# A Mamba block with a gated FFN on one core: the projection stage's stores, issued in another order

## The chip, the cores and the metric

The kernel runs on one NeuronCore of a Trainium2 chip. The metric is the device time of one execution in microseconds. Three runs of the kernel before gave 6450.88, 6458.57 and 6459.31 us, so the median is 6458.57 us. The profiled execution is the one of 6459.31 us.

## The reference

The input is 4 sequences of 2048 tokens with 256 channels, all in float32. A layer norm feeds a Mamba block, whose own norm is followed by these steps (cut to what matters here):

```python
xz = xn @ W_in                              # 256 -> 2 x 512
xi, z = jnp.split(xz, 2, axis=-1)
u = jax.nn.silu(causal_conv4(xi) + conv_b)
x_dbl = u @ W_xproj                         # 512 -> 16 + 64 + 64
delta = jax.nn.softplus(dt_r @ W_dt + b_dt)
h = h * exp(delta * A) + (delta * u) * B    # a scan over the tokens, 512 x 64 states
y = (h . C + u * D) * silu(z)
out = residual + y @ W_out
```

Then come a second layer norm, an FFN with int32 weights scaled by 1/127 (silu(gate) * up, then down), and two residual additions.

## The kernel before, in words

The program has four stages, each a block of its own that ends with a barrier: `norm_stage`, `project_stage`, `scan_stage`, `output_stage`. They hand data over through scratch tensors in HBM. The change touches `project_stage` alone.

`project_stage` goes over the 8192 tokens in 16 tiles of 512 (TW = 512, NT = 16), four tiles to a sequence. `over_tiles` runs three sequences in a hardware loop whose body is four steps, and writes the last sequence out as four more steps. Step i of an engine is a fixed list, and the engines are ordered by semaphores only:

- TensorE (PE), step i: `front` of tile i+1 (x @ W_in, 32 matmul instructions, line 467), `back` of tile i (line 476 for dt, B and C, line 482 for delta), then `turn(i)` (line 497): it transposes the bf16 parts of delta*u and of B into `turn_bank`, two banks in turn.
- ScalarE (ACT), step i: `front` of tile i+1 (lines 530 and 535), the copies out of PSUM (lines 549 to 555), silu of u (line 542), the exponentials of softplus (lines 561 to 568), and last `take_turns(i)` (lines 577 and 583). `take_turns(i)` copies the transposed blocks out of `turn_bank` into the SBUF tiles `u_turn` and `b_turn`. These exist once, so line 573 waits until the stores of the previous step's content have landed: `act.wait_ge(turns_stored, i * 144 + 144)`. Nine stores of 16 make 144 per step, and 144 are given at the start, so `take_turns(i)` waits for the stores of step i-1.
- VectorE (DVE), step i: the rest of softplus of tile i (lines 623 to 631), the convolution of tile i+2 (`front`, lines 607 and 610), which needs ACT's copies of line 530 for tile i+2, and then `split(i)` (lines 641 to 647), which cuts delta and delta*u of tile i into bf16 parts.
- GpSimd (POOL), step i: delta*u (line 681), and the third parts (lines 683 to 689). Line 685 is the third part of delta and raises `d3_done`.
- SyncE (SP), step i, issues every store: `front_stores` of tile i+1 (`sz`, `u`: 1 MB each), `turn_stores(i)` (eight 512 KB stores into `u_rows`, line 438, and one into `b_rows`, line 440), and `back_stores(i)` (eight 512 KB stores into `delta_rows`, line 430, and 256 KB of C, line 431). All of them go through one hardware queue in the order of issue.

`turn_stores(i)` waits for the eleven copies of `take_turns(i)`, `back_stores(i)` for `d3_done` of tile i. `turns_stored` is read by ACT (line 573), `dparts_stored` by DVE before `split` of the next tile (line 640), `c_stored`, `u_stored` and `sz_stored` by ACT before the buffers are written again. In the texts, S(i) is the start of `take_turns(i)` on ACT, and D(i) the moment at which SP issues the first of the back stores of tile i.

Of the kernel before, what the change touches and what calls it, by code (L numbers as in the profile page):

```python
# [36 lines left out]
TW = 512  # L37
# [16 lines left out]
COMBOS = [(i, j) for j in range(3) for i in range(3) if i + j < 4]  # L54
# [258 lines left out]
def project_stage(nc, d, xnT):  # L313

    with ExitStack() as ctx:
        def sb(name, shape, dt=F32):
            return ctx.enter_context(nc.sbuf_tensor(name, shape, dt))

        def sem(name):
            return ctx.enter_context(nc.semaphore(name))  # L320
# [16 lines left out]
        c_out = sb("p_c_out", [P, 2, TW])  # L337
# [42 lines left out]
        c_stored = [sem("c_stored0"), sem("c_stored1")]  # L380
# [6 lines left out]
        def over_tiles(eng, step):  # L387

            def batch(b, last):
                for c in range(TPB):
                    def at(c):
                        if c < TPB:
                            return b * TPB + c, c, b
                        return None if last else ((b + 1) * TPB + (c - TPB), c - TPB, b + 1)
                    step(b * TPB + c, c, b, at(c + 1), at(c + 2))

            with eng.Fori(0, BATCH - 1) as b:
                batch(b, False)  # L400
            batch(BATCH - 1, True)

        @block.sync
        def _(sp):
            wx = d["W_xproj"].rearrange("(m p) n -> p m n", p=P)
            sp.dma_start(w_in[:, :, :], d["W_in"].rearrange("(k p) n -> p k n", p=P)).then_inc(weights, 16)
            sp.dma_start(w_x[:, :, 0:RANK], wx[:, :, 0:RANK]).then_inc(weights, 16)
            for r in range(4):
                at, frm = RANK + NS * r, RANK + NS * (r // 2)
                sp.dma_start(w_x[:, :, at:at + NS], wx[:, :, frm:frm + NS]).then_inc(weights, 16)  # L410
            sp.dma_start(w_dt[:, :], d["W_dt"]).then_inc(weights, 16)
            sp.dma_start(conv_w[:, :, :], d["conv_w"].rearrange("(m p) o k -> p m (o k)", p=P)).then_inc(weights, 16)
            sp.dma_start(conv_b[:, :], d["conv_b"].rearrange("(m p) -> p m", p=P),
                         allow_slow_non_contiguous=True).then_inc(weights, 16)
            sp.dma_start(b_dt[:, :], d["b_dt"].rearrange("(m p) -> p m", p=P),
                         allow_slow_non_contiguous=True).then_inc(weights, 16)

            def tile_of(dram, i):
                return dram.rearrange("(m p) t -> p m t", p=P)[:, :, bass.ds(i * TW, TW)]

            def front_stores(i, c, b):
                sp.wait_ge(in_read, i * 8 + 10)
                sp.dma_start(tile_of(d["sz"], i), sz[:, :, :]).then_inc(sz_stored, 16)
                sp.wait_ge(u_ready, i * 4 + 8)
                sp.dma_start(tile_of(d["u"], i), u[:, c % 2]).then_inc(u_stored[c % 2], 16)

            def back_stores(i, c, b):
                sp.wait_ge(d3_done, i + 2)
                for k, (_, j) in reversed(list(enumerate(COMBOS))):
                    sp.dma_start(tile_of(d["delta_rows"][k], i), dparts[:, j]).then_inc(dparts_stored, 16)  # L430
                sp.dma_start(d["C"][:, bass.ds(i * TW, TW)], c_out[:, c % 2, :]).then_inc(c_stored[c % 2], 16)

            def turn_stores(i):

                rows = bass.ds(i * TW, TW)
                sp.wait_ge(turn_read, i * 11 + 22)
                for k, (_, j) in enumerate(COMBOS):
                    sp.dma_start(d["u_rows"][rows, k, :].rearrange("(s p) q -> p s q", p=P),
                                 u_turn[:, j, :, :]).then_inc(turns_stored, 16)
                sp.dma_start(d["b_rows"][rows].rearrange("(s p) c n -> p s c n", p=P),  # L440
                             b_turn[:, :, :, :]).then_inc(turns_stored, 16)

            def step(i, c, b, ahead1, ahead2):
                if ahead1:
                    front_stores(*ahead1)
                turn_stores(i)
                back_stores(i, c, b)

            front_stores(0, 0, 0)
            over_tiles(sp, step)  # L450
            turn_stores(NT)
            for s in range(2):
                sp.wait_ge(u_stored[s], 16 * (NT // 2 + 1))
                sp.wait_ge(c_stored[s], 16 * (NT // 2 + 1))
            sp.wait_ge(sz_stored, 16 * (NT + 1))
            sp.wait_ge(dparts_stored, 16 * NCB * (NT + 1))
            sp.wait_ge(turns_stored, 144 * (NT + 2))
# [847 lines left out]
```

## Time and profile before

| what | value |
|---|---|
| median of three runs | 6458.57 us |
| profiled execution | 6459.31 us |
| its span | 6457.5 us (1.8 us lie around it) |
| busy over the span | PE 93%, DVE 85%, ACT 52%, POOL 33% |
| DMA queue of SP and its like (q1) | 438.77 MB, 25.6% of 16 engines' span |
| first turn stores of `project_stage` issued | 228.36 us |
| last turn stores issued | 959.85 us |
| first issue of `scan_stage` | 975.65 us |

The program's busy shares are those of the long scan, which fills the span from about 1000 to 5800 us. `project_stage` is the stretch from about 160 to 975 us; what stands at other places of the span says nothing about the lines that the diff touches. In the rows below a time in the first column is counted from the span's start, a bracket is the idle time of the engine ahead of the row with what ended it, and a row without a bracket followed its predecessor on the engine at once.

### The profile page before, as it was taken

To read this page: it belongs to the slowest core of one execution; us is meant where nothing else is said; L and a number is where in the kernel's file an instruction comes from. 1 tells how busy PE (TensorE), PEld (TensorE's weight loads), DVE (VectorE), ACT (ScalarE), POOL (GpSimd) and SP (SyncE) were. 2 spreads that over 40 slices of the span, in tenths; PEclk is the share of its full clock that TensorE was granted. 3 is DMA by queue.
4 is the path that set the end of the run, shared out by engine and by line. 5 is a ranking of instruction groups with operands and counts; after the bars stand their busy time and mean duration, and the time that the engine had idled before them with its cause. 6 is when DMAs were issued, how large, how long until landed. Compare 5 with 4: busy or idle time off the path is not lost. (4 is left out here: it accounts for less than half of the span.)

```text
span 6457.5 us, 156329 instructions
## 1 busy us (share of the span) xinstructions
PE 5991.9 (93%) x46272; PEld 3514.8 (54%) x46304; DVE 5512.5 (85%) x3489; ACT 3333.9 (52%) x7459; POOL 2099.4 (33%) x6848
## 2 busy tenths in 40 slices
PE   2787757999999999999999999999999999988999
PEld 1333324555555555555555555555555555546666
DVE  8566667999999999999999999999999999974443
ACT  1556654555555555555555555555555555541111
POOL 4233334333333333333333333333333333320000
PEclk9887778999999999999999999999999999999999
DMA  4476772111111111111111111111111111123331
GB/s 148 166 239 226 246 258 51 38 37 34 38 36 35 38 36 35 37 36 35 37 36 36 38 35 36 38 35 37 38 34 38 37 34 38 36 58 120 104 104 62
DMA packets 1133185, 452.03 MB, mean 70 GB/s; under 512 B 762608, under 2 KB 1088944, under 8 KB 1132736
## 3 DMA queue, kind: packets, MB, share of 16 engines
q1 hardware_dynamic: 1121456, 438.77, 25.6%
q10 hardware_dynamic: 11664, 12.52, 0.6%
q8 instruction: 26, 0.43, 0.0%
q14 instruction: 39, 0.32, 0.0%
HBM read 229.72 MB, written 221.77 MB: 70 GB/s over the span
## 5 line engine op out<-in xcount | busy, mean ns | idle before, releaser
L917 DVE TENSOR_TENSOR_SCAN s_h<-s_decay,s_ubank 128x1024 f32<-128x1024 f32 x2048 | 4572.2, 2274 | 206.6 <-ACT s_ubank L891 138.0
L876 ACT ACTIVATE s_decay<-s_abank 128x512 f32<-128x512 f32 x4096 | 2223.3, 596 | 1443.3 <-PE s_abank L827 1438.9
L849 PE MATMUL s_ubank<-s_x,s_w 128*128 128x128 bf16 x16384 | 2123.7, 309 | 0.1
L812 PE MATMUL s_ybank<-s_h,s_window 128*16 128x256 f32 x16448 | 1953.7, 603 | 1.8 <-DVE s_h L917 1.8
L849 PEld LDWEIGHTS s_ubank<-s_x,s_w 128*128 128x128 bf16 x16384 | 1715.7, 129 | 73.8 <-DVE s_h L917 0.4
L827 PE MATMUL s_abank<-s_x,s_a 128*128 128x256 bf16 x8192 | 1340.3, 280 | 55.5 <-DMA s_w<-scratch_b_rows 55.5
L952 POOL TENSOR_TENSOR s_carry<-s_decay,s_h 128x32 f32<-128x32 f32 x2016 | 592.2, 294 | 2297.6 <-ACT s_decay L876 2252.4
L827 PEld LDWEIGHTS s_abank<-s_x,s_a 128*128 128x128 bf16 x8192 | 708.2, 108 | 902.9 <-issue 709.0
L812 PEld LDWEIGHTS s_ybank<-s_h,s_window 128*16 128x16 f32 x16448 | 408.5, 104 | 820.0 <-issue 817.3
L957 POOL TENSOR_TENSOR s_seed<-s_carry,s_first 128x32 f32<-128x32 f32 x2048 | 518.2, 253 | 699.6 <-ACT s_first L885 559.2
L959 POOL TENSOR_TENSOR s_decay<-s_none 128x32 f32<-128x32 f32 x2048 | 510.0, 249 | 0.3
L891 ACT ACTIVATE s_ubank<-s_seed 128x32 f32<-128x32 f32 x2048 | 415.2, 203 | 136.8 <-PE s_ubank L849 2.4
L885 ACT ACTIVATE s_first<-s_firstbank 128x256 f32<-128x256 f32 x256 | 98.6, 385 | 450.6 <-PE s_firstbank L838 450.6
L1131 PE MATMUL o_gu<-o_xparts,o_wgu 128*128 128x512 bf16 x1120 | 250.9, 379 | 24.0 <-DVE o_hid L1234 22.2
L1175 ACT ACTIVATE o_sg<-o_gu 128x512 f32<-128x512 f32 x96 | 57.4, 598 | 410.1 <-PE o_gu L1131 409.3
L497 PE MATMUL p_turn<-p_ident,p_uparts 128*128 128x128 bf16 x816 | 96.9, 308 | 159.6 <-POOL p_b_parts L689 74.2
L467 PE MATMUL p_in<-xnT,p_w_in 128*128 (+1 forms) x512 | 228.1, 602 | 15.7 <-DMA p_b_dt<-in_b_dt 12.8
L1131 PEld LDWEIGHTS o_gu<-o_xparts,o_wgu 128*128 128x128 bf16 x1152 | 111.0, 98 | 159.2 <-DVE o_hid L1234 33.0
L497 PEld LDWEIGHTS p_turn<-p_ident,p_uparts 128*128 128x128 bf16 x816 | 79.0, 141 | 197.8 <-issue 119.6
L1141 PE MATMUL o_ob<-o_wd,o_hid 128*128 128x256 f32 x768 | 170.0, 381 | 10.6 <-DVE o_hid L1234 10.6
L467 PEld LDWEIGHTS p_in<-xnT,p_w_in 128*128 128x128 f32 x512 | 97.1, 193 | 136.0 <-issue 111.4
L476 PE MATMUL p_bk<-p_u,p_w_x 128*128 128x512 f32 (+1 forms) x384 | 170.7, 597 | 0.0
(121 smaller groups left out, 3019.2 us busy)
## 6 DMA issues: line engine op xcount, KB each, us to landing
scratch_u_rows<-p_u_turn SPq DMA_DIRECT2D x136, 512.0 KB, 5.7
scratch_delta_rows<-p_dparts SPq DMA_DIRECT2D x128, 512.0 KB, 5.7
s_x<-scratch_delta_rows SPq DMA_DIRECT2D x1024, 64.0 KB, 3.5
s_x<-scratch_u_rows SPq DMA_DIRECT2D x2048, 32.0 KB, 1.7
scratch_y<-s_y SPq DMA_DIRECT2D x1036, 16.0 KB, 1.4
scratch_sz<-p_sz SPq DMA_DIRECT2D x16, 1024.0 KB, 6.7
scratch_u<-p_u SPq DMA_DIRECT2D x16, 1024.0 KB, 8.2
s_w<-scratch_b_rows SPq DMA_DIRECT2D x256, 64.0 KB, 2.4
```

The source lines that it names most:

```text
L467: last = nc.tensor.matmul(in_bank[:, m % 2, :], w_in[:, k, m * P:(m + 1) * P], xnT[:, k, bass.ds(i * TW, TW)], start=(k == 0), stop=(k == ...
L497: last = nc.tensor.transpose(turn_bank[:, g % 2, n * P:(n + 1) * P], src, ident[:, :])
L812: last = nc.tensor.matmul(y_bank[32 * ct:32 * ct + WIN, 0:PAIRS], window[:, s, t * WIN:(t + 1) * WIN], H[s][:, :, t], start=(tt == 0), sto ...
L827: last = nc.tensor.matmul(a_bank[:, b, jj], a_w[:, half, j, :], x1[:, g, :, half, j, s * T:(s + 1) * T], start=True, stop=True)
L849: last = nc.tensor.matmul(dst.rearrange("p q t -> p t q"), w2[:, g, 4 * s + e, :], x2[:, s, :, e, q:q + 16], start=True, stop=True)
L876: nc.scalar.activation(decay[:, k % RING, 16 * b:16 * b + 16, :], a_bank[:, b].rearrange("p j r t -> p (j r) t"), ACT.Exp).then_inc(exp_do ...
L891: nc.scalar.activation(u_bank[:, k % 2, :, 0], seed[:, k % CPS, :], ACT.Identity).then_inc(seeded, 1)
L917: nc.vector.tensor_tensor_scan(H[s][:, PT * k:PT * k + PT, :].rearrange("p q t -> p (q t)"), decay[:, k % RING].rearrange("p q t -> p (q t)"),
L952: nc.gpsimd.tensor_tensor(carry[:, k % CPS, :], decay[:, k % RING, :, 0], before, ALU.mult).then_inc(carried, 1)
L957: nc.gpsimd.tensor_tensor(seed[:, k % CPS, :], carry[:, k % CPS, :], first[:, s, PT * k:PT * k + PT], ALU.add).then_inc(carried, 1)
L959: nc.gpsimd.tensor_tensor(decay[:, k % RING, :, 0], none[:, :], none[:, :], ALU.mult).then_inc(carried, 1)
L1131: last = nc.tensor.matmul(gu[:, m % 2, r, :], wgu[:, r, kk, m * P:(m + 1) * P], xparts[:, part, kk, :], start=(n == 0), stop=(n == 3 * KD ...
```

## The change

In SP's list for a step, the back stores now stand ahead of the turn stores. Inside `back_stores` the store of C is issued first and the eight `delta_rows` stores run upwards over `COMBOS` instead of downwards. No other engine's list changes, and the same number of stores with the same bytes is issued.

```diff
             def back_stores(i, c, b):
                 sp.wait_ge(d3_done, i + 2)
-                for k, (_, j) in reversed(list(enumerate(COMBOS))):
+                sp.dma_start(d["C"][:, bass.ds(i * TW, TW)], c_out[:, c % 2, :]).then_inc(c_stored[c % 2], 16)
+                for k, (_, j) in enumerate(COMBOS):
                     sp.dma_start(tile_of(d["delta_rows"][k], i), dparts[:, j]).then_inc(dparts_stored, 16)
-                sp.dma_start(d["C"][:, bass.ds(i * TW, TW)], c_out[:, c % 2, :]).then_inc(c_stored[c % 2], 16)
...
             def step(i, c, b, ahead1, ahead2):
                 if ahead1:
                     front_stores(*ahead1)
+                back_stores(i, c, b)
                 turn_stores(i)
-                back_stores(i, c, b)
```

The first place is a step of the last sequence, tile 13, on SP. `waits` names the semaphore: `d3_done` is raised by POOL's line 685, `turn_read` by ACT's `take_turns`, `in_read` and `u_ready` by ACT for the next tile. Before:

```order
L423 DMA scratch_sz<-p_sz 128x4x512 [waits in_read]
L425 DMA scratch_u<-p_u 128x4x512 [waits u_ready]
L438 DMA scratch_u_rows<-p_u_turn 128x4x512 [waits turn_read]
L438 DMA scratch_u_rows<-p_u_turn 128x4x512 x7
L440 DMA scratch_b_rows<-p_b_turn 128x4x512
L430 DMA scratch_delta_rows<-p_dparts 128x4x512 [waits d3_done]
L430 DMA scratch_delta_rows<-p_dparts 128x4x512 x7
L431 DMA scratch_C<-p_c_out 128x512
```

The same step of the changed kernel on SP:

```order
L423 DMA scratch_sz<-p_sz 128x4x512 [waits in_read]
L425 DMA scratch_u<-p_u 128x4x512 [waits u_ready]
L429 DMA scratch_C<-p_c_out 128x512 [waits d3_done]
L431 DMA scratch_delta_rows<-p_dparts 128x4x512 x8
L438 DMA scratch_u_rows<-p_u_turn 128x4x512 [waits turn_read]
L438 DMA scratch_u_rows<-p_u_turn 128x4x512 x7
L440 DMA scratch_b_rows<-p_b_turn 128x4x512
```

The nine turn stores (lines 438 and 440) moved behind the wait for `d3_done` and behind the nine back stores.

The second place is SP's end of the stage, from tile 15 on, which has no front stores. Before:

```order
L438 DMA scratch_u_rows<-p_u_turn 128x4x512 [waits turn_read]
L438 DMA scratch_u_rows<-p_u_turn 128x4x512 x7
L440 DMA scratch_b_rows<-p_b_turn 128x4x512
L430 DMA scratch_delta_rows<-p_dparts 128x4x512 [waits d3_done]
L430 DMA scratch_delta_rows<-p_dparts 128x4x512 x7
L431 DMA scratch_C<-p_c_out 128x512
L438 DMA scratch_u_rows<-p_u_turn 128x4x512 [waits turn_read]
L438 DMA scratch_u_rows<-p_u_turn 128x4x512 x7
L440 DMA scratch_b_rows<-p_b_turn 128x4x512
```

The same place of the changed kernel on SP:

```order
L429 DMA scratch_C<-p_c_out 128x512 [waits d3_done]
L431 DMA scratch_delta_rows<-p_dparts 128x4x512 x8
L438 DMA scratch_u_rows<-p_u_turn 128x4x512 [waits turn_read]
L438 DMA scratch_u_rows<-p_u_turn 128x4x512 x7
L440 DMA scratch_b_rows<-p_b_turn 128x4x512
L438 DMA scratch_u_rows<-p_u_turn 128x4x512 [waits turn_read]
L438 DMA scratch_u_rows<-p_u_turn 128x4x512 x7
L440 DMA scratch_b_rows<-p_b_turn 128x4x512
```

The back stores of tile 15 moved ahead of its turn stores; the additional `turn_stores(16)` stays last, and now follows `turn_stores(15)` directly.

## Rows read from the trace of the kernel before

**Rows 1.** Busy time by stretch: columns are engines, then PEclk, DMA share, GB/s.

```profile
228.00:898.00 670.00, 522.56 (x1739) 240.13 (x1738) 462.96 (x407) 407.88 (x507) 236.52 (x71) 0.79 0.69 236
```

**Rows 2.** Timeline of SP over one step: start, length, instruction, number.

```profile
611.17 8.91 SPq L438 DMA_DIRECT2D scratch_u_rows<-p_u_turn  x8
620.26 1.22 SPq L440 DMA_DIRECT2D scratch_b_rows<-p_b_turn  x1
636.75 8.92 SPq L430 DMA_DIRECT2D scratch_delta_rows<-p_dparts  x8
645.84 1.22 SPq L431 DMA_DIRECT2D scratch_C<-p_c_out  x1
647.34 1.02 SPq L423 DMA_DIRECT2D scratch_sz<-p_sz  x1
```

**Rows 3.** Timeline of ACT, DVE and POOL over the same step.

```profile
602.42 1.92 ACT L577 ACTIVATE p_u_turn<-p_turn 128x1024 bf16<-128x1024 bf16 x2
...
611.67 0.73 DVE L607 TENSOR_SCALAR p_acc<-p_xi,p_conv_w 128x512 f32<-128x512 f32 x1 [4.14 <-ACT p_xi L530]
...
625.55 0.43 DVE L657 CAST p_b_parts<-p_b_in 128x512 bf16<-128x512 f32 x1
...
631.61 4.98 POOL L685 TENSOR_TENSOR p_dparts<-p_w,p_dparts 128x2048 bf16<-128x2048 f32 x1 [3.49 <-DVE p_dparts L647]
...
650.03 1.92 ACT L577 ACTIVATE p_u_turn<-p_turn 128x1024 bf16<-128x1024 bf16 x2
```

**Rows 4.** Timeline of the first step, ACT, PE and SP.

```profile
219.61 1.92 ACT L577 ACTIVATE p_u_turn<-p_turn 128x1024 bf16<-128x1024 bf16 x2
...
220.67 1.95 PE L497 MATMUL p_turn<-p_ident,p_uparts 128*128 128x128 bf16 x16 [8.27 <-ACT p_u_turn L577]
...
254.14 8.97 SPq L430 DMA_DIRECT2D scratch_delta_rows<-p_dparts  x8
```

**Rows 5.** Timeline of SP near the stage's end.

```profile
897.56 8.92 SPq L438 DMA_DIRECT2D scratch_u_rows<-p_u_turn  x8
906.53 1.37 SPq L440 DMA_DIRECT2D scratch_b_rows<-p_b_turn  x1
909.58 10.19 SPq L430 DMA_DIRECT2D scratch_delta_rows<-p_dparts  x8
919.82 1.36 SPq L431 DMA_DIRECT2D scratch_C<-p_c_out  x1
```

**Rows 6.** DMA from 897 to 927 us: 40 slices, then packets; last, C's landing.

```profile
GB/s 0 8 337 336 335 343 325 356 328 350 329 348 329 345 339 344 336 350 320 352 326 355 329 352 329 350 328 348 326 340 344 330 351 343 345 347 355 324 3 0
DMA packets 9120, 9.18 MB, mean 306 GB/s; under 512 B 288, under 2 KB 8992, under 8 KB 9120
...
scratch_C<-p_c_out SPq DMA_DIRECT2D x1, 256.0 KB, 6.1
```

**Rows 7.** SP's last store and its wait for it: us in total, times, longest.

```profile
968.84 1.32 SPq L440 DMA_DIRECT2D scratch_b_rows<-p_b_turn  x1
...
SPq L457 <- DMA scratch_b_rows<-p_b_turn: 4.8, 1, 4.8
```

**Rows 8.** Timeline of ACT and DVE in the last steps.

```profile
888.97 1.92 ACT L577 ACTIVATE p_u_turn<-p_turn 128x1024 bf16<-128x1024 bf16 x2
...
895.80 3.15 DVE L657 CAST p_b_parts<-p_b_in 128x512 bf16<-128x512 f32 x1 [1.73 <-PE p_turn L497]
...
951.55 1.94 ACT L577 ACTIVATE p_u_turn<-p_turn 128x1024 bf16<-128x1024 bf16 x2 [23.07 <-PE p_turn L497]
```

**Rows 9.** Busy time by stretch, with PEclk ahead of the last two columns.

```profile
609.00:610.00 1.00, 1.00 (x5) 0.52 (x4) 0.00 (x0) 1.00 (x3) 1.00 (x1) 1.00 0.00 0
...
941.00:950.00 9.00, 0.00 (x0) 0.00 (x0) 4.29 (x3) 0.00 (x0) 5.51 (x3) 0.50 1.02 340
...
957.00:958.00 1.00, 0.70 (x11) 0.53 (x12) 0.00 (x0) 1.00 (x2) 0.00 (x0) 1.00 0.06 23
```

**Rows 10.** The 16 stores of C, line 431: from issue to landing.

```profile
DMA to landing us min/median/max: 5.4/5.5/7.2
```

## The prediction

> **What bounds the kernel now.** I read the page's slices first. They show that the stage with the changed lines ends near 975 us and that the scan behind it is bound by its own engines, so only the stretch up to 975 us can move. The busy times by stretch come second. In the steady part of the stage no engine is full and the DMA engines are busy 0.69 of the time at 236 GB/s [rows 1]. The stage is thus a cycle of waits, and the question is which wait closes it. Third came the timeline of one step. ACT starts `take_turns` at 602.42 and again at 650.03, and the second row has no bracket [rows 3]: ACT came to it straight from its own exponentials and did not wait for the turn stores. From the first such start at 219.61 [rows 4] to the fifteenth at 888.97 [rows 8] there are 669.36 us in 14 steps, 47.8 us each. This cycle runs through ACT and PE; the stores lie beside it.
>
> Fourth came SP's timeline [rows 2]. After the copies SP issues the nine turn stores from 611.17 to 621.48, waits for POOL's line 685, and issues the back stores from 636.75. The turn stores move 9 x 512 KB = 4.72 MB. At the 340 GB/s that the queue moves when it is full [rows 6] that is 13.9 us. Some 1.4 us go to the start and the last landing (worked out below from a longer burst), so they have landed at about 626.5. ACT needs that at 650.03, so the turn stores have 23.5 us to spare.
>
> **What the change moves.** No store is added or dropped. For a step, the nine turn stores now stand behind SP's wait for `d3_done` of the same tile and behind C and eight delta stores. Their condition has been met long before, so in the step shown they would be issued not at 611.17 but right after the back stores, which start at 636.75. All 18 then form one burst of 9.18 MB in one queue. The trace holds such a burst. From 897.56 SP issues nine turn stores, and before the queue is drained the nine back stores follow, C last [rows 5]. The queue stays full at about 340 GB/s [rows 6], and C lands 6.1 us after its issue at 919.82, at 925.92. The burst takes 925.92 - 897.56 = 28.4 us from first issue to last landing, 1.4 more than 9.18 MB / 340 GB/s = 27.0. The bytes are the same in the changed kernel, with C first and `b_rows` last.
>
> In the step shown the turn stores would therefore land at 636.75 + 28.4 = 665.1, and ACT wants to start `take_turns` at 650.03. The spare 23.5 us become a lack of 15.1 us. What is queued behind ACT's waiting instruction is the remaining copies, then `front` of the tile after next (line 530). For that DVE's convolution waits (the bracket of 4.14 us at 611.67 [rows 3]), for the convolution `split`, for `split` POOL's line 685, and for this the back stores. That closes a new cycle: back stores, turn stores landed, `take_turns`, convolution, `split`, line 685, back stores.
>
> **Length of the new cycle.** From S to D the trace has 636.75 - 602.42 = 34.33 us in the step shown [rows 2, 3], and 254.14 - 219.61 = 34.53 us in the first step, where PE had stood idle for 8.27 us ahead of the transposes [rows 4]. In the changed kernel PE will have waited longer still, so I take 34.4, between the two. The burst is 28.4 us. From landing to the release of a waiting engine I take 0.1: SP's last store, issued at 968.84, ended its issue at 970.16, and SP's wait for it took 4.8 us, to 974.96, which is 6.1 us after the issue, the same figure as C's landing [rows 6, 7]. The sum is 34.4 + 28.4 + 0.1 = 62.9 us a step. ACT and PE alone could do a step in 47.8, so the new cycle decides.
>
> **The sum.** S(0) does not move, since `take_turns(0)` waits for nothing. S(14) lies 14 x 62.9 = 880.6 us behind it instead of 669.36: +211.2 us. The last two steps have no convolution ahead of `split`. There DVE starts `split` after the transposes, and SP issued the first back store at 909.58 [rows 5], 20.6 us after 888.97. In that step the cast of line 657 took 3.15 us at 895.80, because POOL's delta*u ran beside it [rows 8]; without it the cast takes 0.43 [rows 3]. In the changed kernel delta*u is done while ACT waits, so D comes 20.6 - 2.7 = 17.9 us after S. With 28.4 + 0.1 a step takes 46.4 us, two take 92.8, and before they took 951.55 - 888.97 = 62.6 [rows 8]: +30.2 us. From S(16) to the end of the stage nothing changes. Together +241.4 us on the profiled execution's 6459.31 (its span of 6457.5 and the 1.8 around it): 6700.7, taken as 6701. The median of the runs is 6458.57, 0.7 lower, which is nothing beside the range.
>
> **Edits costed at nothing.** C first and the deltas in rising order: DVE and ACT wait for all nine together by count and a step later, and C's 256 KB are in the burst anyway. The front stores of the next tile are issued behind the burst and not behind the back stores alone. ACT needs `sz` landed before line 535 writes it again, some 15 us after S; 1 MB at 340 GB/s behind the burst lands about 3 us after S. If that cover were gone, a step would cost those 3 us more. The back stores gain nothing: they waited for `d3_done` before and still do.
>
> **What is not seen in the trace.** A step in which ACT waits 15 us for a DMA does not occur before. Its release could cost nothing or up to 1 us more than the 0.1, which is 14 us over the stage. The burst could gain from C's place (0.3 us) or be stretched by SP's slower issue, seen as 10.19 us for eight instead of 8.92 [rows 2, 5], though the queue stayed full meanwhile. S to D could be 34.3 or 35.0. The step is then between 62.3 and 64.0, and the sum between 6692 and 6718.
>
> **Rivals.**
> First, a cold TensorE. ACT's wait leaves PE idle for some 19 us in each step, and the convolution hangs on four outputs of line 467 at 1.7 us each at full clock. If these ran at the half level, S to D would grow by up to 6.9 us in the 14 steps that have them, 97 us in all: 6798. Against it: after the idle stretch from 941 to 950, at granted 0.50 (1.2 GHz), the clock was back at 1.00 (2.4 GHz) by 957 to 958, 5.5 us after S(16) at 951.55 [rows 8, 9]. In the steady step it is 1.00 at 609, 6.6 us after S [rows 9], and PE's `front` starts only about then. So the transposes of `take_turns` run cold in both kernels and warm the clock for `front`. The Trainium skill (TensorE: Matmul & The Clock Gate, HAM oscillation — how this bites in real kernels) says that a loop whose matmuls wait for a DMA in every round falls back to half clock each time; by it this rival would be the forecast. The rows agree that the clock falls, and show that what runs at the half level is the transposes. Chance 0.05.
>
> Second, the queue is not first in, first out. The front stores (2 MB) stand right behind the turn stores, and if the engines shared their time, the last turn store would land up to 2 MB / 340 GB/s = 6.2 us later: 16 x 6.2 = 99, so 6800. Against it: C, issued at 645.84 with `sz` behind it at 647.34 [rows 2], lands after 5.5 us in the median [rows 10], sooner than the 6.1 of the C with nothing behind it [rows 6]. Chance 0.05.
>
> Third, the other side: the wait moves but does not bind. The place is ACT's line 573, and the price is zero: 6459. It decides if the burst lands within 650.03 - 636.75 = 13.3 us of D, which less 1.4 us asks for 9.18 MB in 11.9 us, 771 GB/s; no slice of the burst is above 356 [rows 6]. That the stage as a whole is DMA-bound, so that the order of stores would not matter, falls too, since the engines are busy 0.69 [rows 1]. Nothing becomes faster by it, as ACT, PE, DVE and POOL keep their lists. Chance 0.02.
>
> Fourth, a smaller loss: `split` starts earlier than I think once ACT waits, because DVE and POOL have less beside them. For the convolution this can't come before ACT's copies; a whole 3 us a step would give 16 x 3 = 48 less, 6653. Chance 0.05.
>
> **How the numbers follow.** The forecast has 0.83 and its own range is 6692 to 6718. The rivals on both sides have 0.17. The range reaches a little to either side for what I can't see, 6680 to 6732, and leaves out the rivals. Within 0.2% of 6459 is 13 us, about what a measurement of this kernel can tell from no change. Only the third rival lies there, 0.02; faster has 0.01 for what I have not thought of; slower has 0.97.
>
> **What would show it.** Right: in the profile after, ACT's first copy of `take_turns` has a bracket of about 15 us, released by the DMA of `b_rows`; SP issues C, eight delta, eight `u_rows` and `b_rows` without a gap; the starts of `take_turns` lie 62.9 us apart; D lies 34.4 behind S; the DMA share of the steady stage falls from 0.69 to about 0.69 x 47.8 / 62.9 = 0.52; and the scan keeps its length. Wrong: a first xi copy more than 9.3 us behind S (the first rival), `b_rows` landing later than 28.4 us after D (the second), no bracket at `take_turns` (the third), a D nearer to S than 34 us (the fourth).

## The result, and the profile after

The changed kernel takes 6700.26 us in the median of four runs (6699.3 to 6700.79); the kernel before, with one run more than the three above, 6458.94. The ratio is 1.0377, with a 95% interval from 1.0358 to 1.0394: slower by 241 us. The forecast was 6701, with a range from 6680 to 6732.

The profiled execution of after took 6696.66 us, with a span of 6694.9. First the timeline of ACT and PE around the start of `take_turns` in one step. A bracket is the idle time ahead of the row, and what ended it.

```profile
659.13 1.94 ACT L577 ACTIVATE p_u_turn<-p_turn 128x1024 bf16<-128x1024 bf16 x2 [15.07 <-DMA scratch_b_rows<-p_b_turn]
660.21 1.95 PE L497 MATMUL p_turn<-p_ident,p_uparts 128*128 128x128 bf16 x16 [18.78 <-ACT p_u_turn L577]
```

In [rows 3] the same row of ACT at 650.03 had no bracket. Now ACT stands idle for 15.07 us, and what releases it is the landing of the last turn store. PE waits behind it. SP's timeline shows why that store is late (start, length, instruction, number):

```profile
630.56 0.34 SPq L429 DMA_DIRECT2D scratch_C<-p_c_out  x1
631.07 9.02 SPq L431 DMA_DIRECT2D scratch_delta_rows<-p_dparts  x8
640.36 11.02 SPq L438 DMA_DIRECT2D scratch_u_rows<-p_u_turn  x8
651.56 1.21 SPq L440 DMA_DIRECT2D scratch_b_rows<-p_b_turn  x1
653.06 1.13 SPq L423 DMA_DIRECT2D scratch_sz<-p_sz  x1
...
693.72 0.34 SPq L429 DMA_DIRECT2D scratch_C<-p_c_out  x1
```

All 18 stores follow one another without a wait, as against the two groups of [rows 2]. From 630.56 to ACT's release at 659.13 there are 28.57 us; the forecast had 28.4 for the burst and 0.1 for the release. From S at 659.13 to the next D at 693.72 there are 34.59 us; the forecast had 34.4. Between them stands the chain that the forecast named:

```profile
668.71 0.60 ACT L530 ACTIVATE p_xi<-p_in 128x512 f32<-128x512 f32 x1
669.44 0.49 DVE L607 TENSOR_SCALAR p_acc<-p_xi,p_conv_w 128x512 f32<-128x512 f32 x1 [20.36 <-ACT p_xi L530]
...
688.71 4.98 POOL L685 TENSOR_TENSOR p_dparts<-p_w,p_dparts 128x2048 bf16<-128x2048 f32 x1 [3.49 <-DVE p_dparts L647]
```

DVE's convolution waits 20.36 us for ACT's first copy of xi, and line 685 ends at 693.69, just ahead of D.

The waits of the stage, in total (engine, line, what it waited for: us, times, longest), ACT's first and then SP's:

```profile
ACT p_u_turn L577 <- DMA scratch_b_rows<-p_b_turn: 268.7, 16, 38.1
```

```profile
SPq L429 <- POOL p_dparts L685: 582.8, 16, 45.3
SPq L438 <- ACT p_b_turn L583: 14.2, 1, 14.2
```

ACT's wait exists in all 16 steps that could have it. SP now waits almost only for `d3_done`; the condition of the turn stores costs it time once, at the very end.

The busy times over the steady part of the stage, to be read beside [rows 1] (PEclk, DMA share and GB/s are the last three figures):

```profile
228.00:1105.00 877.00, 510.55 (x1719) 234.32 (x1718) 458.04 (x404) 404.70 (x499) 235.56 (x70) 0.73 0.53 180
```

About the same work stands in 877 us instead of 670: PE is busy for 511 us (523 before), DVE for 458 (463), ACT for 405 (408). The engines wait longer. The DMA share falls from 0.69 to 0.53 with the same bytes, so the queue did not become a bound by being full either.

Where the 237.4 us between the two spans (6694.9 and 6457.5) lie is counted from four marks in the two traces. S(0) lies at 216.49 instead of 219.61, so the norm stage and the start were 3.1 us shorter in this execution (over all the traces here S(0) lies between 216.49 and 219.61). From S(0) to the first issue of the scan stage (1216.02, before 975.65) there are 999.53 us instead of 756.04: +243.5. The scan stage and the output stage were shorter by 1.4 and 1.5 us. The whole loss is in the stage that the diff touches.

### The profile page after: what moved, and what is told of

Its sections match the earlier page's. It is cut to its first block and busy times, and to the rows that moved or that the text cites. A ratio compares the mean times of both kernels' runs of the same rounds, so it can differ in the third digit from the quotient of the medians.

```text
span 6694.9 us, 156361 instructions
## 1 busy us (share of the span) xinstructions
PE 5983.9 (89%) x46304; PEld 3510.4 (52%) x46304; DVE 5502.8 (82%) x3489; ACT 3327.8 (50%) x7459; POOL 2090.2 (31%) x6848
## 5 line engine op out<-in xcount | busy, mean ns | idle before, releaser
L607 DVE TENSOR_SCALAR p_acc<-p_xi,p_conv_w 128x512 f32<-128x512 f32 x64 | 31.4, 491 | 335.8 <-ACT p_xi L530 335.8
L577 ACT ACTIVATE p_u_turn<-p_turn 128x1024 bf16<-128x1024 bf16 x102 | 98.8, 1021 | 275.9 <-DMA scratch_b_rows<-p_b_turn 268.7
```

## The experiments

The theory at this point: the time is the wait of `take_turns` for the turn stores, which is as long as the queue needs for the bytes that stand ahead of them, from D on. Rivals: (A) the new order inside `back_stores`, C first, has a part in it; (B) the joined burst of 9.2 MB costs the time by itself, through the queue, the memory or a colder TensorE; (C) being tied to `d3_done` is what costs, and the bytes ahead do not matter; (D) the stores or DVE bound a step of the kernel before, and not ACT and PE.

**The order inside `back_stores` alone.** Against the kernel before:

```diff
-                for k, (_, j) in reversed(list(enumerate(COMBOS))):
+                for at, (k, (_, j)) in enumerate([(NCB - 1, COMBOS[-1])] + list(enumerate(COMBOS))[:-1]):
                     sp.dma_start(tile_of(d["delta_rows"][k], i), dparts[:, j]).then_inc(dparts_stored, 16)
+                    if at == 0:
+                        sp.dma_start(d["C"][:, bass.ds(i * TW, TW)], c_out[:, c % 2, :]).then_inc(c_stored[c % 2], 16)
-                sp.dma_start(d["C"][:, bass.ds(i * TW, TW)], c_out[:, c % 2, :]).then_inc(c_stored[c % 2], 16)
```

> Turn stores stay ahead of the back stores as before; only the order inside back_stores changes (one delta store, then C, then the other deltas upwards). Theory (the time is the landing of the turn stores behind the back stores): nothing changes, 6459 us within 13, starts of take_turns 47.8 us apart, ACT without a DMA wait there. Rival A (C's early place or the rising order of the deltas costs part of the 241 us): clearly over 6472.

Measured: 6455.65 us beside 6455.44, ratio 1.0001 (0.9991 to 1.0011). The first copies of `take_turns` in step 0 and step 14, from ACT's timeline:

```profile
218.90 1.92 ACT L578 ACTIVATE p_u_turn<-p_turn 128x1024 bf16<-128x1024 bf16 x2
...
887.65 1.92 ACT L578 ACTIVATE p_u_turn<-p_turn 128x1024 bf16<-128x1024 bf16 x2
```

That is 47.8 us a step, with no bracket. C stood second here and not first, with the last delta store ahead of it; the exact inner order of the change was not tried alone.

**The exchange alone.** Against the kernel before:

```diff
                 if ahead1:
                     front_stores(*ahead1)
-                turn_stores(i)
                 back_stores(i, c, b)
+                turn_stores(i)
```

> Back stores ahead of turn stores, but inside back_stores the old order (deltas downwards, C last). Theory: the whole loss is there, 6700 us within 12, take_turns 63.0 us apart, b_rows landing 28.4 us after the first back store. Rival A (the inner order is part of it): below 6690.

Measured: 6698.39 us beside 6455.44, ratio 1.0376 (1.0359 to 1.0393), which is the change's own ratio of 1.0377 within the intervals. ACT's wait for `b_rows` is the same too:

```profile
ACT p_u_turn L577 <- DMA scratch_b_rows<-p_b_turn: 267.9, 16, 38.1
```

With the run before this settles rival A: the inner order has no measurable part.

**The wait taken away, the order kept.** Against the changed kernel. The nine turn stores read `b_turn`, which is cleared once and never written again, ACT writes its five copies of B into `u_turn` instead, and line 573 waits for ACT's own last copies. So `u_rows` and `b_rows` receive zeros; shapes and bytes of all stores are those of the change. The main lines:

```diff
...
-                                 u_turn[:, j, :, :]).then_inc(turns_stored, 16)
+                                 b_turn[:, :, :, :].rearrange("p s c n -> p s (c n)")).then_inc(turns_stored, 16)
...
-                act.wait_ge(turns_stored, i * 144 + 144)
+                act.wait_ge(turn_read, i * 11 + 11)
...
-                        nc.scalar.activation(b_turn[:, :, at:at + n, :], src[:, :, :, 0:NS],
+                        nc.scalar.activation(turned_b[:, :, at:at + n, :], src[:, :, :, 0:NS],
...
```

> The changed order with all 18 stores in one burst, but the nine turn stores read a tile that nobody writes again (zeros, so u_rows and b_rows hold zeros), and line 573 waits for ACT's own last copies instead of the stores. Same bytes, same shapes, same order. Theory: ACT never waits for a store, take_turns 47.8 us apart again, 6459 us within 15, though b_rows still lands 28.4 us after the first back store. Rival B (one 9.2 MB burst costs the time by itself, through the queue, the memory or a colder TensorE): stays near 6700.

Measured: 6489.28 us beside 6455.44, ratio 1.005 (1.0034 to 1.0067). 207 of the 241 us are gone with this one wait, though the burst stays joined and as long: `b_rows` is issued 21.0 us after D and lands 7.5 us later in the median, together 28.5. But 34 are left, more than the expectation allowed, so the theory lacked something. ACT's timeline and its waits show what comes next:

```profile
583.86 1.28 ACT L536 ACT_TABLE_LOAD   x1 [3.10 <-DMA scratch_sz<-p_sz]
```

```profile
ACT L536 <- DMA scratch_sz<-p_sz: 19.7, 6, 4.7
ACT p_sz L536 <- DMA scratch_sz<-p_sz: 2.8, 2, 2.0
```

The store of `sz` stands behind the burst, and ACT waits for it before it overwrites the buffer. In the changed kernel ACT stood still until the burst had landed, so this second wait was covered; here it comes out. In the sum 24.9 us lie between S(0) and S(14), 694.3 us instead of 669.4. The rest is at the end, where SP issues the last turn stores only behind the burst of tile 15:

```profile
998.17 2.01 SPq L440 DMA_DIRECT2D scratch_b_rows<-p_b_turn  x1
1007.15 0.35 SPq L760 DMA_DIRECT2D s_a<-scratch_a_image  x1
```

From S(16) at 974.16 to the scan's first issue at 1007.15 there are 33.0 us instead of 24.1 in the kernel before: 8.9 more.

**The second wait taken away too.** Against the run above, `sz` is stored for the tile after next, ahead of the back stores, and ahead of the loop for the first two tiles. The step of SP:

```diff
...
                 if ahead1:
-                    front_stores(*ahead1)
+                    u_store(*ahead1)
+                if ahead2:
+                    sz_store(ahead2[0])
                 back_stores(i, c, b)
                 turn_stores(i)
...
```

> As the run whose turn stores read a tile that nobody writes (u_rows and b_rows hold zeros), and the sz store of the tile after next is issued ahead of the back stores instead of behind the burst. The 34 us that were left in that run are put down to ACT's wait for sz (22.5 us, and what it makes of a step) and to the last turn stores, which start only after the 15th burst (8.9 us). Theory: ACT waits for no store, take_turns 47.8 us apart, what is left is the 8.9 us at the end: 6464 us, range 6456 to 6472. Rival B (joined bursts cost by themselves): still near 6489.

Measured: 6466.04 us beside 6455.54, ratio 1.0014 (1.0005 to 1.0024). No DMA wait of ACT is left in the stage. Two successive starts of `take_turns`:

```profile
597.45 1.92 ACT L584 ACTIVATE p_u_turn<-p_turn 128x1024 bf16<-128x1024 bf16 x2
...
645.04 1.92 ACT L584 ACTIVATE p_u_turn<-p_turn 128x1024 bf16<-128x1024 bf16 x2
```

They lie 47.6 us apart, as before the change, with the back stores ahead of the turn stores in every step. From S(16) to the scan's first issue there are 33.0 us again, so 8.9 of the 10.5 us that are left stand at the end; the rest is within the spread of the ten runs (6454.46 to 6466.99). Rival B falls: beyond the end of the stage, a joined burst has no measurable cost where no engine waits for its last landing.

**The wait moved, the bytes not ahead.** Against the kernel before, one line:

```diff
                     front_stores(*ahead1)
+                sp.wait_ge(d3_done, i + 2)
                 turn_stores(i)
                 back_stores(i, c, b)
```

> The turn stores wait for d3_done but are issued ahead of the back stores, so the wait is moved and the 4.46 MB of the back stores are not ahead of them; both bursts still join. Theory: landing after D takes 4.72 MB / 340 GB/s + 1.4 = 15.3 us instead of 28.4, a step 34.4 + 15.3 + 0.1 = 49.8 us, 14 x (49.8 - 47.8) = 28 us and about 7 in the last two steps: 6494 us, range 6480 to 6506; ACT's wait ahead of take_turns about 2 us. Rival B (the joined burst costs): near 6700. Rival C (being tied to d3_done costs, the bytes ahead do not): near 6700 too.

Measured: 6505.18 us beside 6455.44, ratio 1.0077 (1.006 to 1.0094), at the upper edge of what was expected. From S(0) at 217.56 to S(14) at 919.43 a step takes 50.1 us (expected 49.8), and ACT's wait is short:

```profile
670.57 1.94 ACT L578 ACTIVATE p_u_turn<-p_turn 128x1024 bf16<-128x1024 bf16 x2 [3.37 <-DMA scratch_b_rows<-p_b_turn]
...
932.91 1.23 DVE L642 CAST p_dparts<-p_lw 128x2048 bf16<-128x2048 f32 x1 [6.27 <-DMA scratch_delta_rows<-p_dparts]
```

The loss is 49.7 us where 35 were expected (6494 against 6459), and the second row is the larger part of the miss. Near the end DVE waits 6.27 us for the delta stores of the tile before, which now stand behind the turn stores: S(14) to S(16) takes 77.8 us and not the 70 that were counted. Another 4.5 us lie in the 14 steps and 2.0 between S(16) and the scan. Rivals B and C both asked for 6700: the joined burst and the tie to `d3_done` are here, and only a fifth of the loss.

**Half of the bytes ahead.** Against the changed kernel, `back_stores` is cut in two, C and four delta stores ahead of the turn stores and four behind them:

```diff
...
-                back_stores(i, c, b)
+                back_stores(i, c, b, 0)
                 turn_stores(i)
+                back_stores(i, c, b, 1)
```

> After the wait for d3_done SP issues C and four delta stores, then the nine turn stores, then the other four delta stores. Theory (bytes ahead of the turn stores in one queue): 0.26 + 2.10 + 4.72 = 7.08 MB, landing 7.08 / 0.340 + 1.4 = 22.2 us after D; a step 34.5 + 22.2 + 0.1 = 56.8 us, 14 x (56.8 - 47.8) = 126 and about 18 in the last two steps: 6600 us, range 6588 to 6615, halfway between the 6505 of the run with the wait alone and the 6700 of the change. Rival C (being tied to d3_done or the joined burst costs, the bytes ahead do not): near 6505 or near 6700.

Measured: 6600.79 us beside 6455.54, ratio 1.0226 (1.0209 to 1.0243). One step of it, on SP and ACT:

```profile
650.86 0.34 SPq L430 DMA_DIRECT2D scratch_C<-p_c_out  x1
...
673.26 1.94 ACT L579 ACTIVATE p_u_turn<-p_turn 128x1024 bf16<-128x1024 bf16 x2 [10.33 <-DMA scratch_b_rows<-p_b_turn]
```

From D to the release there are 22.4 us; 22.3 were expected. With 0, 2.36 and 4.46 MB ahead of the turn stores the losses are 50, 145 and 241 us, about 43 us for each MB. That is near what 16 steps must pay for it at 340 GB/s: 1 MB takes 2.9 us, and 16 x 2.9 = 47. Rival C falls with it.

**Work beside the wait, in the kernel before.** If ACT and PE bound a step of the kernel before, a step must become shorter when their chain does, with the stores left alone. PE issues the first two outputs of `front` ahead of `turn`, and ACT puts its five copies of B between the copies of xi:

```diff
...
# TensorE
+                if ahead2:
+                    front(*ahead2, groups=range(2))
                 turn(i)
+                if ahead2:
+                    front(*ahead2, groups=range(2, 2 * MI))
...
# ScalarE
-                take_turns(i)
+                take_u(i)
+                if ahead2:
+                    front(*ahead2, between=[lambda: take_b(i, (0, 1)), lambda: take_b(i, (2, 3)),
+                                            lambda: take_b(i, (4,))])
+                else:
+                    take_b(i, range(5))
...
```

> The order of stores of the kernel before. PE issues the first two of the eight outputs of front (line 467) ahead of turn, where it stands idle, and ACT does the five b_turn copies between the copies of xi, where it waits for PE. Theory (a step before is bound by ACT and PE with the stores beside it): the third output starts 7.0 us behind the start of take_turns instead of 9.9, so a step is 47.8 - 2.9 = 44.9 us, 14 x 2.9 = 41 less: 6415 us, range 6405 to 6440, with no DMA wait on ACT. Rival D (the stores or DVE bound a step before): 6455.

Measured: 6407.14 us beside 6455.54, ratio 0.9926 (0.9909 to 0.9942): 48 us faster than the kernel before. ACT's start and PE's third output in one step:

```profile
616.81 1.92 ACT L585 ACTIVATE p_u_turn<-p_turn 128x1024 bf16<-128x1024 bf16 x2
...
623.57 10.92 PE L467 MATMUL p_in<-xnT,p_w_in 128*128 x24
```

The third output starts 6.8 us behind S. A step takes 44.4 us (S(0) at 217.60, S(14) at 839.34), 3.4 less and not 2.9; ACT and DVE wait for no DMA in it. The saving lies between S and D, 31.1 us in the mean instead of 34.4; from D to the next S there are still 13.3. This rules out the stores. For DVE the run alone does not decide, since its convolution gets xi earlier too. In the kernel before, the step of [rows 3] shows whom ACT waits for between the convolution and its exponentials:

```profile
626.49 0.59 ACT L549 ACTIVATE p_dtr<-p_bk 16x512 f32<-16x512 f32 x1 [2.94 <-PE p_bk L476]
...
630.12 0.60 ACT L552 ACTIVATE p_b_in<-p_bk 128x512 f32<-128x512 f32 x1 [3.04 <-PE p_bk L476]
```

It waits for PE, and DVE's `split` releases neither; of DVE's work only line 623 (1.23 us at 646.93) stands in ACT's way, ahead of line 568. Rival D falls. The two edits were not run apart, and where the additional half microsecond comes from was not followed.

## Why the prediction was right, and where it missed

- **The place and the releaser.** The spare 23.5 us of the turn stores were to become a lack of 15.1 us at line 573. ACT's waits from S(1) to S(14) are 14.1 to 16.3 us, all released by `b_rows`. The run without that wait gives back 207 of 241 us, so this is shown by a run and not by the trace alone.
- **The new cycle.** Forecast 34.4 + 28.4 + 0.1 = 62.9 us. Over the 14 steps the changed kernel has 34.53 from S to D and 28.51 from D to S in the mean, 63.04 in all. The DMA share of the steady stage was forecast as 0.52 and is 0.53. The burst that was read from the end of the old trace [rows 5, 6] had the right length although its order was another: what counts is the bytes.
- **The end.** S(14) to S(16) was forecast as 92.8 us and took 92.90 (1099.06 to 1191.96). The shorter cast was right too: D comes 17.85 us after S(14), forecast 17.9.
- **The sum.** +241.4 forecast on the profiled execution. The stage gives +243.5 in the two traces, the medians of the runs +241.3. Of the 2.1 us between forecast and stage, 2.0 lie in the 14 steps from S(0) to S(14). That the median came within 1 us of 6701 is partly luck: S(0) was said not to move and came 3.1 us earlier, the two later stages were 2.9 us shorter, and the two profiled executions differ by 237.4 us.
- **The step that missed: S to D, by the clock.** The first rival was put aside because the transposes of `take_turns` run cold and warm the clock for `front`. This holds in 13 of the 14 steps, where S to D takes 33.9 to 34.8 us. It does not hold in step 3, here on ACT's and PE's timeline:

```profile
404.90 1.94 ACT L577 ACTIVATE p_u_turn<-p_turn 128x1024 bf16<-128x1024 bf16 x2 [15.93 <-DMA scratch_b_rows<-p_b_turn]
...
411.81 15.85 PE L467 MATMUL p_in<-xnT,p_w_in 128*128 x32
...
413.51 1.28 ACT L530 ACT_TABLE_LOAD   x1
...
415.62 0.60 ACT L530 ACTIVATE p_xi<-p_in 128x512 f32<-128x512 f32 x1 [0.83 <-PE p_in L467]
```

The busy times of the following stretches, with the granted clock as the third figure from the end:

```profile
412.00:414.00 2.00, 2.00 (x3) 0.97 (x4) 0.00 (x0) 1.98 (x5) 0.00 (x0) 0.50 0.00 0
414.00:416.00 2.00, 2.00 (x4) 0.73 (x4) 0.00 (x0) 1.17 (x2) 0.00 (x0) 0.61 0.00 0
```

  The clock is still at 0.50 (1.2 GHz) when `front` starts at 411.81 and rises to 1.00 (2.4 GHz) only between 414 and 416, 9 to 11 us after S; in the same step of the kernel before it rose within 7 us. `front` takes 15.85 us instead of 13.99 in the step at 659, and S to D becomes 36.45 instead of 34.4: 2.05 us, which is the miss of the 14 steps. That ACT's long wait makes the clock late, as the first rival has it, is not shown. In the run with the wait moved and the bytes not ahead, step 3 has the same delay with no wait of ACT at all:

```profile
367.49 1.94 ACT L578 ACTIVATE p_u_turn<-p_turn 128x1024 bf16<-128x1024 bf16 x2
...
378.21 0.60 ACT L531 ACTIVATE p_xi<-p_in 128x512 f32<-128x512 f32 x1 [0.84 <-PE p_in L468]
```

  The first copy of xi comes 10.72 us after S there too. In the run with the exchange alone, step 3 has a wait of 15.72 us and the clock is up within 7 us. What makes it late stays open. The sign that the prediction named for this rival, a first copy of xi more than 9.3 us behind S, could not tell either: in steps 3 and 7 ACT loads a table ahead of that copy (1.28 us, as at 413.51), which puts it at 10.72 and 9.58 us, but in the kernel before it stood at 9.89 and 9.88 in the same steps. The Trainium skill (TensorE: Matmul & The Clock Gate, HAM oscillation — how this bites in real kernels) describes a clock that falls back in every wait for a DMA. Here the granted clock is 0.50 at every S, with that wait and, in the kernel before, without it.
- **What was costed at nothing.** The inner order of `back_stores`: shown by two runs, no measurable part. The store of `sz`: it was said to land about 3 us after S, while ACT needs it some 15 us after S. In the step at 659 it lands about 2.6 us after S (issued at 653.06, 8.7 us to landing in the median), and no engine of the changed kernel waits for it. The price named for a lost cover was 3 us a step. When the first wait was taken away, ACT waited up to 4.7 us for `sz`, but not in every step, and the 14 steps cost 1.8 us each in the mean.
- **The other rivals.** The queue that shares its time between stores did not show: from D to ACT's release there are 28.45 to 28.63 us where `sz` and `u` are issued right behind the burst, and 28.39 and 28.61 in the last two bursts, which have none behind them. The landings of C that the prediction set against this rival did not have the same backlog ahead of them; these bursts do. The fourth, an earlier `split`, did not show either: of the 14 steps only step 12 has S to D below the 34 us named as its sign, 33.93 us, and there it was 33.91 before the change. The third, a wait that does not bind, needed a landing 13.3 us after D, and it came after 28.5.

## What to carry to other kernels

A buffer that exists once ties its producer to the landing of its stores, and the landing is set by all that stands ahead in the same queue, waits included. So before stores are reordered, compare for each of them the time by which somebody needs it landed with the time at which it would land behind its new predecessors; here 23.5 us to spare became 15.1 us too late, by 25.6 us of later issue, the time from 611.17 to D at 636.75, and 13 us of bytes. A free queue (0.53 busy) says nothing about this, and when one such wait is taken away the next store behind the same burst is the next to be looked at.

## What the runs showed of the hardware that was not expected

The first store of a burst is cheap to issue, and later ones are held back: SP spends 0.34 us on C at the head of the burst (and C lands 2.1 us after its issue), where C at the end of a burst took 1.22 us [rows 2]. That is not C's size: in the run with the inner order alone a delta store of 512 KB at the head took 0.37 us. SP spends 11.02 us on the eight `u_rows` stores in the middle, which took 8.91 us in [rows 2] at the head of their group. The landings after issue stretch accordingly: `b_rows` takes 7.5 us in the median after the change, 6.2 before. The time from first issue to last landing did not change by it, 28.5 us against 28.4.

In the changed kernel the granted clock rose about 4 to 7.5 us after S in 13 of the 14 steps with a `front`, and 10.7 us after S in step 3, with the same transposes ahead of it. A forecast that rests on a certain moment for it has to carry that spread; here it was worth 2 us in one step.
